# A first attention stage rebuilt as a deeper pipeline of pairs

## The chip, the cores and the metric

The kernel runs on one core of one Trainium2 chip. The core has five engines that run beside each other and wait for one another through semaphores: TensorE (PE in the profile; its weight loads are PEld), VectorE (DVE), ScalarE (ACT), GpSimd (POOL) and SyncE (SP), which here only issues transfers. PE writes its results to PSUM, which DVE and ACT read; everything else lies in SBUF. The metric is the device time of one execution in microseconds (us); a run of this kernel is given by its median.

## The reference

There are two layers. Layer L0, the first stage, treats 64 batches of 64 channels by 256 positions each:

```python
EPS = 1e-5
def _inorm(x):      # over the 256 positions of a channel
    return (x - mean(x)) * rsqrt(var(x) + EPS)
def conv1x1(W, b, x):
    return einsum('oc,bct->bot', W, x) + b[None, :, None]

Mn = conv1x1(Wn, bn, _inorm(x_c))          # 64 x 256 a batch
Mm = conv1x1(Wm, bm, _inorm(x_s))
A  = softmax(einsum('bct,bcs->bts', Mn, Mm), axis=-1)   # 256 x 256 a batch
Ml = conv1x1(Wl, bl, x_s)
Mo = einsum('bcs,bts->bct', Ml, A)
x  = conv1x1(Wo, bo, Mo) + x_c
```

Layer L1 takes this x as 64 batches of 64 tokens of 256 features and runs two blocks of layer norm, cross attention (16 heads of 128, 64 keys and one bias key) and residual, then layer norm, a matrix of 256 by 1024, GELU, a matrix of 1024 by 256 and a residual. All of it is float32.

## The kernel before

The kernel is one program with the order of every engine's work written out by hand. Two batches make a pair: the 64 channels of one lie on partitions 0 to 63, those of the other on 64 to 127. The first stage has 32 pairs (`ZPAIRS`); after it come 128 slots of attention (`super_slot`) and eight blocks of the last layer, which the change leaves as they are.

For each pair i of the first stage the engines do the following.

- SP loads `z_x` and `z_s` (`z_load`) and stores the result `z_o` (`z_store`); between these it issues the weights of the next stage, and the first tokens' load and turn (`turn_out`, `turn_in`).
- DVE takes the statistics (`z_stats`, two BATCH_NORM_STATS2 and two aggregations), POOL forms 1/sqrt(var + EPS) (`z_normalise` of POOL, two small operations) and normalises `z_s` into `z_sn`; DVE normalises `z_x` into `z_xn` (`z_normalise` of DVE).
- PE multiplies both by their weights into bank `ps_pr0` (`z_project_x`, `z_project_s`), and `z_s` by the folded weights of Wl and Wo into `ps_pr1`. ACT moves the results to `z_mn`, `z_mm` (`z_evac_m`) and `z_v` (`z_evac_v`).
- PE forms the logits, 256 by 256 for each batch, as four matmuls of 128 by 256 (`z_logits`). `z_mn` holds a batch's 64 channels with zeros in the other half, so that a matmul over 128 partitions takes one batch alone.
- DVE takes the negated row maximum of each batch (`z_max`), ACT the exponential and its row sum (`z_exp`), DVE the reciprocal and the scaling (`z_probs`).
- PE transposes the probabilities into `ps_c` (`z_transposes`); DVE moves batch 0's to SBUF, ACT batch 1's (`z_ptev`); PE multiplies them by the values into `ps_o0` (`z_values`), and DVE adds the constant and the input (`z_final`).

The order of the pairs is in each engine's loop over i. On PE pair i's logits stand ahead of pair i-1's transposes and values; on ACT pair i-1's `z_ptev` stands between the two exponentials of pair i. `ps_l` (the logits of one pair) is a single buffer, so the logits of pair i+1 wait for the exponentials of pair i. Beside the pairs, DVE does the first layer norm of the next stage in small pieces (`first_stats` and its like, lines 789 to 809), ACT and POOL split four weight pieces into a high and a low part (`Z_SPLITS`, line 109: `split_high`, then `split_low` two pairs later), and at the end ACT prepares the first tokens (`x_high`) and DVE their low part (`x_low`). After the last pair PE begins the next stage with the uses of `PROLOGUE` (line 86): Q 0 to 3, K 0, W 0, K 1 to 3, two PSUM banks in turn.

Of the kernel before, what the change touches and what calls it, by code (L numbers as in the profile page):

```python
# [21 lines left out]
P = 128  # L22
# [14 lines left out]
ZX, ZS = 8, 4  # L37
ZAHEAD = 6
# [62 lines left out]
PROLOGUE_SPLITS = {("Q", 1): ("k", 1), ("Q", 3): ("q", 2), ("K", 3): ("o", 0)}  # L101
# [33 lines left out]
def build(nc, x, ctx, ctx_t, zw, zb, weights, rows, bo, b2, out):  # L135
# [51 lines left out]
    z_w, _ = zs.put("z_w", [P, 4, P])  # L187
# [17 lines left out]
    z_sum, _ = zs.put("z_sum", [P, 2, 2])  # L205
    z_rc, _ = zs.put("z_rc", [P, 2, 2])
# [24 lines left out]
    ps_o = [nc.alloc_psum_tensor(f"ps_o{i}", [P, 512], F32) for i in range(2)]  # L231
# [9 lines left out]
    z_st z_mvd z_eps z_rsd z_norm_x z_norm_s z_s1 z_vmm z_m_ev z_v_ev z_l z_nmx_ok z_exp z_rec z_normd z_t z_pt_ev0 z_pt_ev1 z_pv z_outd  # L241
# [11 lines left out]
    z_pt_ev = [S.z_pt_ev0, S.z_pt_ev1]  # L253
# [23 lines left out]
    with nc.Block() as block:  # L277
# [3 lines left out]
        def _(e):  # L281
# [45 lines left out]
            for k in range(1, ZS):  # L327
                z_load(k)
            load_rows(0)
            load_bo(0)  # L330
            for i in range(ZS, ZAHEAD):
                e.wait_ge(S.z_vmm, i - ZS + 1)
                z_load(i)
            for i in range(ZPAIRS):
                if i == 12:
# [4 lines left out]
                if i == 28:  # L340
# [130 lines left out]
        def _(e):  # L471
            e.memset(ident[:], 0.0).then_inc(S.consts_ok, 1)
            e.memset(pbt_sb[:].bitcast(F32), 0.0).then_inc(S.consts_ok, 1)
# [4 lines left out]
            e.memset(z_mn[:], 0.0).then_inc(S.consts_ok, 1)  # L478
# [803 lines left out]
```

## Time and profile before

| | |
|---|---|
| three runs | 2146.52, 2148.32 and 2149.39 us, median 2148.32 |
| the profiled execution | 2149.39 us, span 2147.6 us |
| busy time | PE 2111.7 us (98%), ACT 1053.9 (49%), DVE 1041.1 (48%), POOL 261.0 (12%) |
| the chain that ended last | PE 94%, DVE 3%, ACT 1% |
| first stage | first logits at 12.71 us, first matmul of Q at 201.71 us |

The span is the time from the first to the last instruction that the profiler shows; the execution's own time is 1.8 us longer. A share of busy time is a mean over stages with different limits: for a change to the first stage the first 200 us count. A row of the timeline gives the start, the duration, the engine, the line, the operation, and in square brackets how long the engine stood idle before it and what released it. A matmul of float32 operands appears as two records, a transpose as one.

### The profile page before, as it was taken

The page shows a single profiled execution, that of the slowest core. Times are in us where ns is not written, and L with a number is a line of the kernel's source. Part 1 is how long each engine was busy: PE and PEld are TensorE (multiplying, and loading weights), DVE is VectorE, ACT ScalarE, POOL GpSimd, SP SyncE. Part 2 cuts the span into 40 slices and gives each one's busy share as a digit, 9 for nine tenths or more (in the row PEclk, how much of TensorE's full clock was granted, in tenths as well). Part 3 has the DMA queues.
Part 4 walks back from the last instruction along what each step waited for, and adds up shares of the span by engine and source line. Part 5 has one row for each costly group of instructions (what it writes and reads, how often), then busy time and mean ns, then how long its engine had stood idle before and what let it go on. Part 6 is the DMA issues. An engine that isn't in the chain of part 4 may idle for free.

```text
span 2147.6 us, 51982 instructions
## 1 busy us (share of the span) xinstructions
PE 2111.7 (98%) x22347; PEld 1820.9 (85%) x22347; DVE 1041.1 (48%) x2124; ACT 1053.9 (49%) x1859; POOL 261.0 (12%) x278
## 2 busy tenths in 40 slices
PE   8999999999999999999999999999999999999999
PEld 6766788888888888888888888888888888888988
DVE  6997444444444444444444343434343434455563
ACT  5776554444444444444544444444444444445654
POOL 4452220000000000001231000000000000011110
PEclk9999999999999999999999999999999999999999
DMA  5422122222222222223422222212121212223432
GB/s 170 140 68 79 19 50 50 50 50 51 50 51 51 51 51 51 51 50 110 122 73 50 50 50 51 51 42 59 41 60 43 57 42 53 58 70 94 136 99 69
DMA packets 447695, 140.16 MB, mean 65 GB/s; under 512 B 383052, under 2 KB 432618, under 8 KB 447466
## 3 DMA queue, kind: packets, MB, share of 16 engines
q1 hardware_dynamic: 447466, 136.83, 25.7%
q8 instruction: 177, 2.90, 0.6%
q14 instruction: 52, 0.43, 0.1%
HBM read 73.83 MB, written 29.36 MB: 48 GB/s over the span
## 4 chain that ended last, share of the span: by engine, by line
PE 94%; DVE 3%; ACT 1%; issue 1%; DMA 1%; SPq 0%; POOL 0%; POOLq 0%; ACTq 0%
PE ps_pr L1060 53%; PE ps_o L1179 17%; PE ps_c L1163 7%; PE ps_l L1148 6%; PE ps_o L1222 4%; PE ps_l L1032 2%; PE ps_o L1052 1%; PE ps_c L1042 1%; DVE z_p L755 1%; DVE g_lo L855 1%; PE ps_pr L1110 1%; DVE z_nmx L747 1%; PE ps_pr L1021 0%; PE ps_pr L1017 0%; PE ps_pr L1024 0%
## 5 line engine op out<-in xcount | busy, mean ns | idle before, releaser
L916 DVE TENSOR_REDUCE small<-ps_l 128x8 f32<-128x520 f32 x128 | 89.4, 699 | 641.6 <-PE ps_l L1148 641.6
L681 ACT ACTIVATE cx_hi<-ps_c 128x512 fp32r<-128x512 f32 x254 | 150.7, 593 | 482.2 <-PE ps_c L1163 482.2
L1179 PE MATMUL ps_o<-w_hi_o,cx_hi 128*128 128x256 f32 x1016 | 288.9, 284 | 0.0
L1179 PE MATMUL ps_o<-w_lo_o,cx_hi 128*128 128x256 f32 x1016 | 287.4, 283 | 0.0
L1179 PE MATMUL ps_o<-w_hi_o,cx_lo 128*128 128x256 f32 x1016 | 287.1, 283 | 0.0
L617 ACT ACTIVATE k_sb<-ps_pr,prm 128x512 f32<-128x512 f32 x256 | 176.3, 689 | 172.9 <-PE ps_pr L1060 172.9
L1060 PE MATMUL ps_pr<-h_hi,w_hi_q 128*128 128x512 f32 x640 | 257.6, 402 | 2.2 <-ACT g_raw L636 2.2
L1060 PE MATMUL ps_pr<-h_lo,w_hi_q 128*128 128x512 f32 x640 | 250.4, 391 | 0.0
L1060 PE MATMUL ps_pr<-h_hi,w_lo_q 128*128 128x512 f32 x640 | 249.5, 390 | 0.0
L613 ACT ACTIVATE q_sb<-ps_pr,prm 128x512 f32<-128x512 f32 x256 | 176.7, 690 | 136.6 <-PE ps_pr L1060 136.6
L621 ACT ACTIVATE v_sb<-ps_pr 128x512 f32<-128x512 f32 x256 | 153.1, 598 | 142.7 <-PE ps_pr L1060 142.7
L1060 PE MATMUL ps_pr<-w_hi_v,c_hi 128*128 128x512 f32 x512 | 206.6, 404 | 0.0
L1179 PEld LDWEIGHTS ps_o<-w_hi_o,cx_hi 128*128 128x128 f32 x1016 | 194.5, 191 | 6.5 <-issue 2.1
L1060 PE MATMUL ps_pr<-w_lo_v,c_hi 128*128 128x512 f32 x512 | 200.0, 391 | 0.0
L1060 PE MATMUL ps_pr<-c_hi,w_hi_k 128*128 128x512 f32 x512 | 199.3, 389 | 0.0
L1060 PE MATMUL ps_pr<-c_hi,w_lo_k 128*128 128x512 f32 x512 | 199.2, 389 | 0.0
L1060 PE MATMUL ps_pr<-c_lo,w_hi_k 128*128 128x512 f32 x512 | 199.2, 389 | 0.0
L1060 PE MATMUL ps_pr<-w_hi_v,c_lo 128*128 128x512 f32 x512 | 199.2, 389 | 0.0
L1179 PEld LDWEIGHTS ps_o<-w_lo_o,cx_hi 128*128 128x128 f32 x1016 | 194.5, 191 | 4.0
L1179 PEld LDWEIGHTS ps_o<-w_hi_o,cx_lo 128*128 128x128 f32 x1016 | 194.4, 191 | 0.0
L910 DVE TENSOR_TENSOR cx_lo<-ps_c,cx_hi 128x512 fp32r<-128x512 f32 x254 | 158.8, 663 | 0.0
L1163 PE MATMUL ps_c<-pt_sb,v_sb 64*64 64x64 f32 x8192 | 148.7, 221 | 0.9 <-DMA pt_sb<-s_sb 0.9
(155 smaller groups left out, 3692.7 us busy)
## 6 DMA issues: line engine op xcount, KB each, us to landing
pt_sb<-s_sb SPq DMA_DIRECT2D x1024, 32.0 KB, 2.0
x_st<-x_scratch SPq DMA_DIRECT2D x41, 512.0 KB, 3.8
x_turned<-x_st SPq DMA_DIRECT2D x68, 128.0 KB, 2.9
x_t<-x_turned SPq DMA_DIRECT2D x17, 512.0 KB, 3.8
ct_st<-ctx_t SPq DMA_DIRECT2D x16, 512.0 KB, 4.0
x_scratch<-x_st SPq DMA_DIRECT2D x16, 512.0 KB, 3.0
w_raw_q<-weights SPq DMA_DIRECT2D x12, 512.0 KB, 4.8
z_x<-x SPq DMA_DIRECT2D x32, 128.0 KB, 2.2
```

Of the source, the lines that this page charges most:

```text
L613: e.activation(q_sb[:, place(idx), :], ps_pr[bank][:], ACT.Identity, bias=parameter(0, layer)[:, head:head + 1]).then_inc(S.q_ev, 1)
L617: e.activation(k_sb[:, idx % HG, :, 0:Q], ps_pr[bank][:].rearrange("p (a c) -> p a c", c=Q), ACT.Identity, bias=parameter(1, layer)[:, hea ...
L621: e.activation(v_sb[:, idx % PAIRS, :], ps_pr[bank][:], ACT.Copy).then_inc(S.v_ev, 1)
L681: e.activation(by_batch(context(U)[0], b), ps_c[b][:].rearrange("p (s q) -> p s q", q=Q), ACT.Copy).then_inc(S.cxhi_done, 1)
L910: e.tensor_tensor(lo, ps_c[b][:].rearrange("p (s q) -> p s q", q=Q), hi.bitcast(F32), ALU.subtract).then_inc(S.cxlo_done, 1)
L916: e.reduce_max(four(mx), logits, AX.X).then_inc(S.max_done, 1)
L1032: ins = e.matmul(ps_l[:, b, 256 * tc:256 * tc + 256], z_mn[:, b, P * tc:P * tc + P], z_mm[:], start=True, stop=True)
L1060: ins = e.matmul(dst, a, b, start=(n == 0), stop=(n == len(terms) - 1))
L1148: ins = e.matmul(ps_l[64 * b:64 * b + 64, i, KEYS * j:KEYS * j + KEYS], q_sb[:, place(HG * n + j), t:t + Q], k_sb[:, j, 2 * (p0 + i) + b, ...
L1163: ins = e.matmul(ps_c[b][64 * c:64 * c + 64, o:o + Q], v_sb[r, p0 + i, k:k + 64], pt_sb[r, HG * i + hh, :], start=True, stop=True, skip_gr ...
L1179: ins = e.matmul(ps_o[ph][:, D * i:D * i + D], a[:, i, P * hh:P * hh + P], b[:, hg, D * hh:D * hh + D], start=(hg == 0 and i == 0 and hh = ...
L1222: ins = e.matmul(ps_o[p // 2][:, D * (p % 2):D * (p % 2) + D], g[:, j, t], w, start=(j == 0 and n == 0), stop=(j == FT - 1 and n == 2))
```

## The change

Logits. `z_mn` and `z_mm` are double buffers without zeros. A batch's logits are computed from its 64 partitions alone, in tiles of 64 by 64: the batch picks the half of the rows, a half of the positions picks the half of the columns. Values. The sums over positions are split by halves of the partitions as well, again as tiles of 64 by 64, in two parts: part 0 opens both banks of `ps_o`, part 1 adds the other half. Both parts of a pair stand around a later pair's logits.

Depth. Pair i+2 is projected in iteration i, pair i-1 transposed, pair i-2 multiplied by its values. `z_s` has six buffers and loads run eight pairs ahead. ACT moves both transposes (`z_ptev`), right behind both exponentials. DVE scales a pair's probabilities in one TENSOR_TENSOR of 128 by 1024, with the reciprocals read as a broadcast. POOL normalises `z_x` as well, from pair 2 on.

Ends. SP loads the folded weights' sources (`z_w`) first; POOL makes `ident` first. The first tokens are turned four pairs earlier, `x_high` stands in pair 29, `x_low` in pair 31, and the values of the last two pairs stand between the Q uses of the next stage.

```diff
@@ SP
-            z_load(0)
             for r in halves:
                 e.dma_start(z_w[r, :, r], zw.rearrange("n p c -> p n c")).then_inc(S.z_wld, 16)
+            z_load(0)
...
@@ POOL
+                if i >= 2:
+                    e.tensor_scalar(z_xn[:], z_x[:, i % ZX, :], z_mv[:, par, 0, 0:1], z_rs[:, par, 0:1], ALU.subtract, ALU.mult).then_inc(S.z_norm_x, 1)
...
-                if i - 2 in Z_SPLITS:
-                    split_low(*Z_SPLITS[i - 2], 0)
+                if i - 4 in Z_SPLITS:
+                    split_low(*Z_SPLITS[i - 4], 0)
@@ ACT
             def z_ptev(i):
-                e.wait_ge(S.z_t, i * 2 + 2)
-                e.activation(z_pt[:, 1].rearrange("p a t -> p (a t)"), ps_c[1][:], ACT.Copy).then_inc(S.z_pt_ev1, 1)
+                ge(e, S.z_pv, i)
+                for b in range(2):
+                    e.wait_ge(S.z_t, i * 2 + (b + 1))
+                    e.activation(z_pt[:, b].rearrange("p a t -> p (a t)"), ps_c[b][:], ACT.Copy).then_inc(S.z_pt_ev, 1)
...
-                for b in range(2):
-                    r = slice(64 * b, 64 * b + 64)
-                    e.activation(z_mn[r, b, :], ps_pr[0][r, 0:256], ACT.Identity, bias=z_b[r, 0:1])
-                e.activation(z_mm[:], ps_pr[0][:, 256:512], ACT.Identity, bias=z_b[:, 1:2]).then_inc(S.z_m_ev, 1)
+                ge(e, S.z_l, i - 1)
+                e.activation(z_mn[:, i % 2, :], ps_pr[0][:, 0:256], ACT.Identity, bias=z_b[:, 0:1])
+                e.activation(z_mm[:, i % 2, :], ps_pr[0][:, 256:512], ACT.Identity, bias=z_b[:, 1:2]).then_inc(S.z_m_ev, 1)
...
             for i in range(ZPAIRS):
+                if i == 0:
+                    z_evac_m(1)
                 z_exp(i, 0)
+                z_exp(i, 1)
                 if i > 0:
                     z_ptev(i - 1)
-                if i + 1 < ZPAIRS:
-                    z_evac_m(i + 1)
-                z_exp(i, 1)
-                if i + 1 < ZPAIRS:
-                    z_evac_v(i + 1)
+                if i + 2 < ZPAIRS:
+                    z_evac_m(i + 2)
+                z_evac_v(i)
...
+                if i == 29:
+                    x_high(0)
@@ DVE
-            def z_probs(i, b):
...
-                for tc in range(2):
-                    ins = e.tensor_scalar(z_p[:, par, b, tc, :], z_p[:, par, b, tc, :], z_rc[:, b, tc:tc + 1], None, ALU.mult)
-                ins.then_inc(S.z_normd, 1)
+            def z_probs(i):
+                e.wait_ge(S.z_exp, i * 2 + 2)
+                e.reciprocal(z_rc[:], z_sum[:]).then_inc(S.z_rec, 1)
+                e.wait_ge(S.z_rec, i + 1)
+                e.tensor_tensor(z_p[:, i % 2], z_p[:, i % 2], z_rc[:].unsqueeze(2).to_broadcast([P, 4, D]), ALU.mult).then_inc(S.z_normd, 1)
...
                 z_max(i, 0)
-                if i > 0:
-                    z_probs(i - 1, 1)
                 z_max(i, 1)
-                if i > 0:
-                    z_ptev(i - 1)
-                if i + 2 < ZPAIRS:
-                    z_stats(i + 2)
-                z_probs(i, 0)
-                if i > 0:
-                    z_final(i - 1)
-                if i + 2 < ZPAIRS:
-                    z_normalise(i + 2)
+                if i + 3 < ZPAIRS:
+                    z_stats(i + 3)
+                if i > 1:
+                    z_final(i - 2)
+                if i == ZPAIRS - 1:
+                    x_low(0)
+                z_probs(i)
@@ PE
+            def z_logits(i):
+                e.wait_ge(S.z_m_ev, i + 1)
+                ge(e, S.z_exp, i * 2)
+                for tc in range(2):
+                    for c in range(2):
+                        for b, r in enumerate(halves):
+                            t = P * tc + 64 * c
+                            ins = e.matmul(ps_l[halves[c], b, 256 * tc:256 * tc + 256], z_mn[r, i % 2, t:t + 64], z_mm[r, i % 2, :],
+                                           start=True, stop=True, skip_group_check=True)
+                ins.then_inc(S.z_l, 1)
...
+            def z_values(i, part):
+                if part == 0:
+                    e.wait_ge(S.z_pt_ev, i * 2 + 2)
+                    e.wait_ge(S.z_v_ev, i + 1)
+                    ge(e, S.z_outd, i)
+                else:
+                    e.wait_ge(S.z_pv0, i + 1)
+                for sc in range(2):
+                    for b in range(2):
+                        for n, r in enumerate(halves):
+                            k = n ^ part
+                            ins = e.matmul(ps_o[k][halves[b], 0:P], z_v[r, i % 2, sc, 64 * b:64 * b + 64], z_pt[r, b, sc, P * k:P * k + P],
+                                           start=(part == 0 and sc == 0), stop=(part == 1 and sc == 1), skip_group_check=True)
+                ins.then_inc(S.z_pv if part else S.z_pv0, 1)
...
+            for n, use in enumerate(PROLOGUE):
+                if n == 0:
+                    e.wait_ge(S.z_m_ev, ZPAIRS)
+                if n == 1:
+                    e.wait_ge(S.z_v_ev, ZPAIRS)
+                if n == 2:
+                    z_values(ZPAIRS - 2, 0)
+                    z_transposes(ZPAIRS - 1)
+                    z_values(ZPAIRS - 2, 1)
+                if n == 4:
+                    z_values(ZPAIRS - 1, 0)
+                    z_values(ZPAIRS - 1, 1)
                 project(use)
```

The order on PE in one iteration of the settled stage, before (L1032 logits, L1017 and L1021 projections, L1042 transposes, L1024 value weights, L1052 values):

```order
L1032 MATMUL ps_l<-z_mm,z_mn 128x256 x4
L1017 MATMUL ps_pr<-z_xn,z_wt 128x256
L1042 MATMUL ps_c<-ident,z_p 128x128 x8
L1021 MATMUL ps_pr<-z_sn,z_wt 128x256
L1024 MATMUL ps_pr<-z_wt,z_s 128x128 x2
L1052 MATMUL ps_o<-z_pt,z_v 64x256 x4
```

and of the changed kernel (L1069 values, L1036 logits, L1053 transposes, L1024 and L1026 projections, L1043 value weights):

```order
L1069 MATMUL ps_o<-z_pt,z_v 64x128 x8
L1036 MATMUL ps_l<-z_mm,z_mn 64x256 x8
L1069 MATMUL ps_o<-z_pt,z_v 64x128 x8
L1053 MATMUL ps_c<-ident,z_p 128x128 x8
L1024 MATMUL ps_pr<-z_xn,z_wt 128x256
L1026 MATMUL ps_pr<-z_sn,z_wt 128x256
L1043 MATMUL ps_pr<-z_wt,z_s 128x128 x2
```

The values of pair i-2 moved from the end of the iteration to both sides of the logits of pair i; their first half now stands ahead of the logits.

The order on ACT in one iteration, before (L568 exponential, L586 values, L574 transposes, L580 and L581 projections):

```order
L568 ACTIVATE z_p,z_sum<-ps_l,z_nmx 128x256 x2
L574 ACTIVATE z_pt<-ps_c 128x512
L580 ACTIVATE z_mn<-ps_pr,z_b 64x256 x2
L581 ACTIVATE z_mm<-ps_pr,z_b 128x256
L568 ACTIVATE z_p,z_sum<-ps_l,z_nmx 128x256 x2
L586 ACTIVATE z_v<-ps_pr 128x256
```

and of the changed kernel (L575 exponential, L583 transposes, L588 and L589 projections, L594 values):

```order
L575 ACTIVATE z_p,z_sum<-ps_l,z_nmx 128x256 x4
L583 ACTIVATE z_pt<-ps_c 128x512 x2
L588 ACTIVATE z_mn<-ps_pr,z_b 128x256
L589 ACTIVATE z_mm<-ps_pr,z_b 128x256
L594 ACTIVATE z_v<-ps_pr 128x256
```

All four exponentials of pair i now stand together, ahead of both copies of pair i-1's transposes. With the waits of PE above it follows that PE's values of pair i-1, and behind them the logits of pair i+1, come after the exponentials of pair i and after those two copies.

## Rows read from the trace of the kernel before

**Rows 1.** Windows, one stretch: length, busy us and instructions by engine, granted clock, DMA.

```profile
100.00:150.00 50.00, 43.98 (x262) 33.74 (x263) 47.97 (x132) 34.62 (x107) 26.69 (x29) 1.00 0.21 66
```

**Rows 2.** Timeline, weight loads ahead of the logits of pairs 2, 11, 12, 31.

```profile
24.95 0.73 PEld L1032 LDWEIGHTS ps_l<-z_mm,z_mn 128*128 128x128 f32 x4
...
73.27 0.73 PEld L1032 LDWEIGHTS ps_l<-z_mm,z_mn 128*128 128x128 f32 x4 [0.48 <-ACT z_mm L581]
...
80.66 0.73 PEld L1032 LDWEIGHTS ps_l<-z_mm,z_mn 128*128 128x128 f32 x4 [0.48 <-ACT z_mm L581]
...
192.57 0.73 PEld L1032 LDWEIGHTS ps_l<-z_mm,z_mn 128*128 128x128 f32 x4 [0.48 <-ACT z_mm L581]
```

**Rows 3.** Chain that ended last, one iteration: start, us, engine, tile, line.

```profile
104.42 2.04 PE ps_l L1032 x8
106.89 1.03 PE ps_c L1042 x8
...
108.81 1.09 PE ps_o L1052 x8
```

**Rows 4.** Timeline, ACT: an exponential and what follows two; a transposes' copy, what follows.

```profile
104.27 0.47 ACT L568 ACTIVATE z_p<-ps_l,z_nmx 128x256 f32<-128x256 f32 x1
...
105.16 0.39 ACT L586 ACTIVATE z_v<-ps_pr 128x256 f32<-128x256 f32 x1
...
22.98 0.60 ACT L574 ACTIVATE z_pt<-ps_c 128x512 f32<-128x512 f32 x1 [0.47 <-PE ps_c L1042]
23.47 0.94 ACT L580 ACTIVATE z_mn<-ps_pr,z_b 64x256 f32<-64x256 f32 x2
```

**Rows 5.** Groups of instructions up to 220 us, by form: busy us, mean ns.

```profile
L747 DVE TENSOR_REDUCE z_nmx<-ps_l 128x2 f32<-128x512 f32 x64 | 43.7, 683 | 8.8 <-PE ps_l L1032 8.5
L492 POOL TENSOR_SCALAR z_sn<-z_s,z_mv,z_rs 128x256 f32<-128x256 f32 x32 | 43.3, 1354 | 4.9 <-PE ps_pr L1021 1.5
L766 DVE SCALAR_TENSOR_TENSOR z_o<-ps_o,z_c,z_x 128x256 f32<-128x256 f32 x32 | 15.2, 476 | 2.3 <-PE ps_o L1052 2.3
L803 DVE TENSOR_SCALAR x_st<-x_st,mv,rstd 128x256 f32<-128x256 f32 x4 | 2.3, 568 | 0.0
L813 DVE TENSOR_TENSOR h_lo<-h_raw,h_hi 128x1024 fp32r<-128x1024 f32 x1 | 1.2, 1224 | 0.2 <-ACT h_hi L651 0.2
```

**Rows 6.** Chain that ended last, 1000 to 1045 us: the next stage's values.

```profile
1005.04 1.09 PE ps_c L1163 x64
```

**Rows 7.** Timeline, DVE: a pair's statistics, and what follows its aggregation.

```profile
84.36 0.42 DVE L733 BATCH_NORM_STATS2 z_st<-z_x 128x6 f32<-128x256 f32 x1
...
85.30 0.13 DVE L752 RECIPROCAL z_rc<-z_sum 128x2 f32<-128x2 f32 x1
```

**Rows 8.** Timeline, DVE and POOL operations that read SBUF at one time, and alone.

```profile
75.24 2.70 DVE L755 TENSOR_SCALAR z_p<-z_p,z_rc 128x256 f32<-128x256 f32 x2
...
259.91 2.40 POOL L514 TENSOR_TENSOR w_lo_v<-w_raw_v,w_hi_v 128x1024 fp32r<-128x1024 f32 x1
...
261.40 0.94 DVE L930 TENSOR_TENSOR pb_sb<-s_sb,small 128x8 f32<-128x8 f32 x1
...
245.95 0.17 DVE L930 TENSOR_TENSOR pb_sb<-s_sb,small 128x8 f32<-128x8 f32 x1
```

**Rows 9.** Chain that ended last, the stage's end; then PE's first K from the timeline.

```profile
197.41 1.41 ACT h_raw L648 x2
198.84 1.06 ACT h_hi L651
...
201.78 7.04 PE ps_pr L1060 x30
...
207.29 0.39 PE L1060 MATMUL ps_pr<-c_hi,w_hi_k 128*128 128x512 f32 x1
```

**Rows 10.** Timeline, SP's queue at the start.

```profile
0.72 0.39 SPq L294 DMA_DIRECT2D z_x<-x  x1
...
1.63 1.41 SPq L324 DMA_DIRECT2D z_w<-zw  x2
```

More of the change, by code:

```diff
@@ L36 @@
 ZPAIRS = BATCH // 2
-ZX, ZS = 8, 4
-ZAHEAD = 6
+ZX, ZS, ZL = 8, 6, 4
+ZAHEAD = 8
 ALL = LAYERS * BLOCKS
@@ L186, in build @@
     zs = Space(nc, shared_at)
-    z_w, _ = zs.put("z_w", [P, 4, P])
     z_wt, _ = zs.put("z_wt", [P, 4, P])
@@ L230, in build @@
     ps_c = [nc.alloc_psum_tensor(f"ps_c{i}", [P, 512], F32) for i in range(2)]
-    ps_o = [nc.alloc_psum_tensor(f"ps_o{i}", [P, 512], F32) for i in range(2)]
+    ps_oo = nc.alloc_psum_tensor("ps_o", [P, 2, 512], F32)
+    ps_o = [ps_oo[:, i, :] for i in range(2)]
     scr = nc.dram_tensor("x_scratch", (3 * BLOCKS, TOK, D), F32, kind="Internal").ap()
@@ L324, in _ @@
                 e.dma_start(z_w[r, :, r], zw.rearrange("n p c -> p n c")).then_inc(S.z_wld, 16)
+            z_load(0)
             for r in halves:
                 e.dma_start(z_b[r, :], zb).then_inc(S.z_bld, 16)
-            for k in range(1, ZS):
+            for k in range(1, ZL):
                 z_load(k)
@@ L330, in _ @@
             load_bo(0)
-            for i in range(ZS, ZAHEAD):
-                e.wait_ge(S.z_vmm, i - ZS + 1)
+            for i in range(ZL, ZAHEAD):
+                e.wait_ge(S.z_mvd, i - ZL + 1)
+                if i >= ZS:
+                    e.wait_ge(S.z_vmm, i - ZS + 1)
                 z_load(i)
             for i in range(ZPAIRS):
-                if i == 12:
+                if i == 10:
                     for k in range(2):
@@ L855, in gelu_low @@
                 e.tensor_tensor(g_lo[:, j, :], g_raw[:, j % 4, :], g_hi[:, j, :].bitcast(F32), ALU.subtract).then_inc(S.m_glo, 1)
-            z_stats(0)
-            z_stats(1)
-            z_normalise(0)
-            z_normalise(1)
+            for i in range(2):
+                z_stats(i)
+                z_normalise(i)
+            z_stats(2)
             e.wait_ge(S.z_bias, 1)
@@ L1025, in z_project_s, with z_transposes @@
                 ins.then_inc(S.z_vmm, 1)
-            def z_logits(i):
-                e.wait_ge(S.z_m_ev, i + 1)
+            def z_transposes(i):
+                e.wait_ge(S.z_normd, i + 1)
                 for b in range(2):
-                    ge(e, S.z_exp, i * 2 + (b - 1))
-                    for tc in range(2):
-                        ins = e.matmul(ps_l[:, b, 256 * tc:256 * tc + 256], z_mn[:, b, P * tc:P * tc + P], z_mm[:], start=True, stop=True)
-                    ins.then_inc(S.z_l, 1)
-            def z_transposes(i):
-                for b in range(2):
-                    e.wait_ge(S.z_normd, i * 2 + (b + 1))
-                    ge(e, z_pt_ev[b], i)
+                    ge(e, S.z_pt_ev, i * 2 + (b - 1))
                     for sc in range(2):
```

150 lines of the change are left out of this document (68 added, 82 removed).

## The prediction

> **What bounds the stage now.** I first took the windows by stage. In 100 to 150 us PE is busy 43.98 of 50 us and DVE 47.97 [rows 1], so two engines are close to full; granted clock 1.00, so the clock explains nothing. Next, where the logits of each pair begin. From pair 2 (24.95) to pair 11 (73.27) nine iterations take 48.32 us, 5.37 each [rows 2]. From pair 2 to pair 31 (192.57) it is 167.62 for 29, so 167.62 - 29 x 5.37 = 11.9 us were lost in single iterations; from pair 11 to 12 it took 7.39, so 2.02 of it there. Then the chain of waits. In a settled iteration it runs over PE alone: logits 2.04, transposes 1.03, values 1.09, the projections between and behind them [rows 3]. PE was the bound of an iteration; other engines bounded the lost ones.
>
> **What the change does to an iteration.** It takes work from PE and DVE. But in the order of the changed kernel I look first for a loop, a piece of work that must follow itself one iteration later, since a loop sets the period however idle the engines are. There is one: ACT's four exponentials of pair i, then ACT's two copies of pair i-1's transposes, then on PE part 0 of pair i-1's values, behind it the logits of pair i+1, then DVE's first maximum, then the exponentials of pair i+1. Before, copies and values of a pair did not stand between the exponentials of one pair and the logits of the next. Its length:
>
> Exponentials: two with their sums take 0.89 from start to the next instruction (105.16 - 104.27), so four take 1.78 [rows 4]. Copies: the second begins 0.49 behind the first (23.47 - 22.98) and lasts 0.60: 1.09 [rows 4].
>
> Value part 0 and logits: the projection between logits and transposes takes 106.89 - 104.42 - 2.04 = 0.43 for two records of 256 columns [rows 3], 0.213 a record, so 0.107 for 128 columns and 0.053 for 64. The next stage's values are 64 records of 64 columns in tiles of 64 by 64 and take 1.09 [rows 6]; four abreast they would need 16 x 0.053 = 0.85, one behind the other 3.4. So four do run abreast, and 0.24 is entry and drain. The old values (8 records of 256, two abreast: 0.85 of 1.09 [rows 3]) have the same 0.24. New: value part 0 is 16 records, 4 x 0.107 = 0.43; logits 16 records, 4 x 0.213 = 0.85. With 0.24 once (the logits follow at once) 1.52; paid twice 1.76.
>
> First maximum 0.68 [rows 5]. Three hand-overs between engines, estimated 0.04 each: DVE took over 0.03 after POOL's end at 262.31 [rows 8].
>
> Sum 1.78 + 1.09 + 1.52 + 0.68 + 0.12 = 5.19, or 5.43 with the second 0.24. I take the middle, 5.30, against 5.37: the period hardly moves although each engine has less to do. Ends for the range: 5.00 (part of the 0.24 and of the hand-overs overlapped; without any it would be 4.83) and 5.60 (0.24 paid at part 1's wait and at the change of tile form too).
>
> Does an engine need more than 5.30? PE: the 1.0 saved at the logits is about what bounded it, less one more 0.24; about 4.6. ACT: 1.78 + 1.09 and three evacuations of 0.47, 0.47 and 0.39: 4.2. DVE: two maxima 1.37, statistics 0.94 (84.36 to 85.30) [rows 7], the output 0.48, a reciprocal of an estimated 0.2, and the scaling. No row shows it; the nearest is a two-input operation of the same 128 by 1024, 1.22 [rows 5], against four scalings before in about 1.25, so this edit itself is worth nothing. DVE 4.2. POOL gains a second normalisation, 1.35 like its first [rows 5]; 3.8 with its two small operations. All fit: the loop decides. 29 x (5.37 - 5.30) = **2.0 us** gained.
>
> **The port.** On the chip's rows a DVE operation with two SBUF inputs waits for POOL: L930 took 0.94 instead of 0.17, and ended at 262.34, when POOL's operation of 259.91 had ended at 262.31 [rows 8]. The old scalings waited too: 2.70 for two [rows 8]. So the scaling can wait for one of POOL's normalisations and these for it. In the order of an iteration, counted from the end of the logits, the scaling is due at about 3.0 (maxima, statistics, output, reciprocal); POOL's normalisations are due after the aggregation (2.4) and two small operations, at about 3.6. The scaling then comes first, ends at 4.25, and POOL's two end at 1.65 of the next iteration, when PE asks for them at 1.6 to 2.0. It just fits, so I cost it at nothing; its cover is the 1.0 by which DVE is ahead of the loop.
> The Trainium skill, "SBUF — State Buffer", section "Who interferes with whom", says that a DVE operation with two SBUF inputs contends with a GpSimd operation that reads SBUF, each holding the shared port for its whole length; it speaks against this change, which makes both longer, and the trace agrees (0.94 against 0.17). By that rule the port is held 1.22 + 2 x 1.35 and POOL's small operations a pair, less than a period; rival 3 is what follows if the order is unlucky.
>
> **The lost iterations.** Before 11.9 us. After: each of four weight splits on POOL (2.4 us, 259.91 as an example [rows 8]) delays POOL's next normalisations; POOL ends them about 1.7 late, PE has about 0.9 spare, so 0.75 each, 3.0 together (ends 0 and 2.02 each). The first tokens' normalisation, 0.57 [rows 5] and a turn of nearly that length, stands ahead of the maximum in pairs 20 to 24, just when POOL holds the port: about 1.0 each, less in the first and last, 3.5 (ends 0 and 6). `x_high`, 1.41 + 1.06 [rows 9], stands in pair 29 against ACT's 1.1 idle: 1.4. The weights' high parts (about 1.1) fit in that idle time. Sum 7.9; gained **4.0 us**. The deeper loads cost nothing: they are issued some two iterations before they are read.
>
> **The ends.** At the start `z_w` moves from behind pair 0's loads to the queue's head, 1.63 - 0.72 = 0.9 us earlier [rows 10], and with it the folded weights that PE's first projection awaits. I take **0.9** (ends 0 and 1.9, if DVE's new order of the first two pairs helps too). At the end, from the beginning of pair 31's logits to the first K, it was 207.29 - 192.57 = 14.72 [rows 2, 9], `x_high` and `x_low` within it. After: logits 0.85 + 0.24; DVE's two maxima, output and `x_low` (1.22 [rows 5]) 3.06, PE idle at its end; Q 0 and 1, six matmuls each of 7.04 / 30 = 0.235 [rows 9], 2.82; part 0, transposes, part 1 of pairs 30 and 31: 0.67 + 1.03 + 0.67; Q 2 and 3 2.82; both parts of pair 31 1.34. Sum 13.5; gained **1.2 us**. The Q work is not saved, only moved over waits.
>
> **Sum.** 2.0 + 4.0 + 0.9 + 1.2 = 8.1 us off the profiled execution's 2149.4 (span 2147.6 and 1.8 around it): 2141.3. That execution lies 1.1 above the median of the runs, so **2140 us**. What follows the stage is bound by PE and shifts as a whole.
>
> **Rivals.**
> 1. The loop is near its floor, 4.83: a handed-over set begins while the last one drains. For it speaks that PE's records of different tiles overlap in the trace; against, that each awaited set has shown its 0.24. 29 x 0.47 = 13.6 more: 2126.
> 2. The 0.24 is paid at each set, period 5.55: 29 x 0.25 = 7.3 less: 2147, no change that can be told. For it speaks that every set behind a wait shows it [rows 3, 6]. "TensorEngine Tiling (Array Packing)" of the Trainium skill, "Key Properties", says that a change of tiling mode drains the engine. By it each iteration pays twice, in and out of the 64 by 64 form; the 0.24 of L1163, which stands between other forms, agrees.
> 3. Slower: the port. If the scaling is late by more than the 1.0 of cover, DVE becomes the loop. It must then wait for both normalisations, 2 x 1.35, on top of 4.3: period 7.0, 29 x 1.7 = 49 more: 2189. One wait alone gives 5.65 and 2150. For it speaks that POOL's two stand directly behind one another; against, that L930 got the port between two POOL operations [rows 8], and the order above.
> 4. The tiles don't do what they say: two abreast instead of four, 0.43 + 0.85 more in the loop, 29 x 1.28 = 37: 2177. Against it stands L1163.
>
> **Chances.** Forecast 0.58 (its own range 2135 to 2146), rival 1 0.12, rival 2 0.17, rival 3 0.09, rival 4 0.04. The range: the period's ends move the time by 29 x 0.30 = 8.7 either way, the lost iterations by about 5, the start by 1; not all at once: 2126 to 2151. About 0.2%, 4.3 us, is what a measurement of this kernel tells from no change. Faster: all but a little of the forecast, rival 1, a little of rival 2: 0.70. Same 0.17, slower 0.13.
>
> **What would show it.** In the changed profile the logits of pairs 3 to 9 should begin 5.2 to 5.4 apart, and ACT's first exponential should wait for the maximum about 1.1 a pair, PE's value part 0 for the copies: that is the loop. If instead PE, ACT or DVE is busy through and the period is under 5, the loop is wrong. Logits over 1.3 for 16 records would mean fewer tiles abreast; a scaling over 1.4 in most pairs, the port. First K should begin near 199.

## The result and the profile after

| | before | changed |
|---|---|---|
| median of 8 runs | 2147.6 us (2145.9 to 2150.2) | 2141.06 us (2138.78 to 2142.55) |
| ratio | | 0.9966, 95% interval 0.9956 to 0.9976 |
| the profiled execution, span | 2149.39, 2147.6 | 2138.78, 2137.0 |
| busy time | PE 2111.7, DVE 1041.1, ACT 1053.9, POOL 261.0 | PE 2081.5, DVE 1006.2, ACT 1048.9, POOL 312.1 |
| the chain that ended last | PE 94%, DVE 3%, ACT 1% | PE 91%, POOL 3%, ACT 2%, DVE 2% |
| first K | 207.29 | 195.07 |

The change is worth 6.5 to 7.3 us, 0.3%; 2140 was predicted. The total is close, but several steps of the sum missed in opposite directions, as the traces show.

A row of the windows gives the stretch and its length, then busy time and number of instructions of PE, PEld, DVE, ACT and POOL, then the granted clock, the DMA share and GB/s. For the changed kernel and the stretch of [rows 1]:

```profile
100.00:150.00 50.00, 42.15 (x608) 33.25 (x600) 41.57 (x96) 38.04 (x122) 46.52 (x43) 1.00 0.26 75
```

DVE fell from 47.97 to 41.57 and POOL is the fullest engine. Still neither sets the pace. One iteration in the timeline of the changed kernel, the rows of the loop alone:

```profile
159.92 0.47 ACT L575 ACTIVATE z_p<-ps_l,z_nmx 128x256 f32<-128x256 f32 x1 [0.42 <-DVE z_nmx L761]
...
161.74 1.10 ACT L583 ACTIVATE z_pt<-ps_c 128x512 f32<-128x512 f32 x2
...
162.89 0.67 PE L1069 MATMUL ps_o<-z_pt,z_v 64*64 64x128 f32 x16 [0.99 <-ACT z_pt L583]
...
163.37 1.04 PE L1036 MATMUL ps_l<-z_mm,z_mn 64*64 64x256 f32 x16
...
164.49 1.29 DVE L761 TENSOR_REDUCE z_nmx<-ps_l 128x2 f32<-128x512 f32 x2 [1.15 <-PE ps_l L1036]
...
165.21 0.47 ACT L575 ACTIVATE z_p<-ps_l,z_nmx 128x256 f32<-128x256 f32 x1 [1.37 <-DVE z_nmx L761]
...
168.66 1.04 PE L1036 MATMUL ps_l<-z_mm,z_mn 64*64 64x256 f32 x16
```

All three engines of the loop wait in it: PE 0.99 for the copies, DVE 1.15 for the logits, ACT 1.37 for the maximum. From the first exponential of one pair to that of the next it is 165.21 - 159.92 = 5.29. Its pieces: exponentials 1.82, copies with hand-over 1.15, value part 0 until the logits begin 0.48, logits with hand-over 1.12, first maximum with hand-over 0.72. The 16 logits behind part 0 take 1.04, and part 0 only 0.48: the entry of 0.24 is paid once for the two sets.

Where the 10.6 us between the two profiled executions come from, by the starts of the logits and the first K, each against the term of the sum that it answers to:

| | predicted gain | in the traces |
|---|---|---|
| period, 29 iterations [rows 2] | 2.0 | 5.37 to 5.287: 2.4 |
| lost iterations | 4.0 (11.9 to 7.9) | 11.9 to 3.3: 8.6 |
| start (pair 2's logits 24.95 to 24.02) | 0.9 | 0.9 |
| end (pair 31's logits to first K, 14.72 to 14.40) [rows 2, 9] | 1.2 | 0.3 |
| first K | 8.1 | 12.2 |
| from there to the end of the program | 0 | -1.6 |

The 5.37 of the first line holds one longer iteration, pair 2 to 3 with 5.49; the others up to pair 11 take 5.355. Counted from these, the period gained 29 x 0.068 = 2.0, as predicted, and the lost iterations fell from 12.3 to 3.3. The sum of the two lines is the same.

After the last iteration (6.72), the one from pair 2 to pair 3 is the longest: in pair 2 DVE's evacuation of the parameters stands ahead of its maximum. The logits of the two pairs in the timeline, 6.43 apart, and what DVE does between them:

```profile
24.02 1.04 PE L1036 MATMUL ps_l<-z_mm,z_mn 64*64 64x256 f32 x16
...
25.76 0.25 DVE L833 COPY prm<-ps_o 128x84 f32<-128x84 f32 x1 [1.79 <-PE ps_o L1116]
...
26.28 1.28 DVE L761 TENSOR_REDUCE z_nmx<-ps_l 128x2 f32<-128x512 f32 x2
...
30.45 1.04 PE L1036 MATMUL ps_l<-z_mm,z_mn 64*64 64x256 f32 x16
```

The first stage gained half as much again as predicted, and part of it is lost again. The experiments follow these two facts.

### The profile page after: what moved, and what is told of

It is laid out like the page before. It is cut to its first block, busy times and chain, and to the rows that moved or that the text cites. A ratio compares the mean times of both kernels' runs of the same rounds, so it can differ in the third digit from the quotient of the medians.

```text
span 2137.0 us, 53985 instructions
## 1 busy us (share of the span) xinstructions
PE 2081.5 (97%) x23371; PEld 1799.6 (84%) x23371; DVE 1006.2 (47%) x1934; ACT 1048.9 (49%) x1859; POOL 312.1 (15%) x307
## 4 chain that ended last, share of the span: by engine, by line
PE 91%; POOL 3%; ACT 2%; DVE 2%; issue 1%; SPq 0%; DMA 0%; ACTq 0%; POOLq 0%; DVEq 0%
PE ps_pr L1077 53%; PE ps_o L1205 17%; PE ps_c L1189 7%; PE ps_l L1174 6%; PE ps_o L1248 4%; ACT z_p L575 1%; PE ps_l L1036 1%; DVE g_lo L863 1%; PE ps_o L1069 1%; POOL z_xn L497 1%; DVE z_nmx L761 1%; POOL z_sn L498 1%; ACT z_pt L583 1%; PE ps_pr L1127 1%; POOL z_rs L493 0%
```

## The experiments

Ratios are to runs of the kernel before on the same chip. The edits are shown in part.

**Breaking the loop.** PE's logits move ahead of both value parts, so that copies and values no longer stand between the exponentials of one pair and the logits of the next.

```diff
@@ PE
             for i in range(ZPAIRS):
-                if i > 1:
-                    z_values(i - 2, 0)
                 z_logits(i)
                 if i > 1:
+                    z_values(i - 2, 0)
                     z_values(i - 2, 1)
```

> Only PE's order differs from the changed kernel: the logits of pair i now stand ahead of both value parts of pair i-2, so ACT's copies and value part 0 no longer stand between the exponentials of one pair and the logits of the next. Loop theory: the loop shrinks from 5.29 to exponentials 1.8 + logits 1.04 + first maximum 0.68 + hand-overs, 3.7, and the engines decide: PE 4.30 of work a pair in the changed kernel plus about 0.25 for the wait between the two value parts, which the logits covered; ACT 3.92, DVE 4.13, POOL 4.12. Period 4.6 (4.4 to 4.9) instead of 5.287, 29 x 0.69 = 20 us. PE then has no spare, so the four weight splits on POOL cost again, 1.2 to 1.8 each: 5 to 7 back. Time about 2127 us (2120 to 2133). Rival, contention: POOL and DVE, each held up by the other (z_xn 1.77 instead of 1.23), or PE's switches of tile form set the period, and it stays above 5.1: 2137 to 2143 us. In the profile: logits 4.6 apart and ACT not waiting for the maximum by the loop theory; logits still 5.2 or more apart by the rival.

Measured: 2128.24 us, ratio 0.9901 (0.9886 to 0.9916). Its timeline, one iteration:

```profile
43.96 1.09 PE L1036 MATMUL ps_l<-z_mm,z_mn 64*64 64x256 f32 x16
...
45.58 0.42 PEld L1069 LDWEIGHTS ps_o<-z_pt,z_v 64*64 64x64 f32 x16 [0.33 <-PE ps_o L1069]
45.85 0.47 ACT L575 ACTIVATE z_p<-ps_l,z_nmx 128x256 f32<-128x256 f32 x1 [0.64 <-DVE z_nmx L761]
...
48.51 1.09 PE L1036 MATMUL ps_l<-z_mm,z_mn 64*64 64x256 f32 x16
```

The logits are 4.55 apart with the same instructions: the loop, and no engine, set 5.29. In a settled pair PE now waits for no other engine. And the iterations behind a weight split are 6.67 to 6.75 long, 2.1 to 2.2 over the period, where in the changed kernel three of them are 0.15 over it and the fourth 0.31.

**The two suspects of the port rival.** First `z_x` normalised by DVE again, behind the scaling; then the scaling as four TENSOR_SCALARs again.

```diff
@@ POOL (first kernel)
-                if i >= 2:
+                if i == 2:
                     e.tensor_scalar(z_xn[:], z_x[:, i % ZX, :], z_mv[:, par, 0, 0:1], z_rs[:, par, 0:1], ALU.subtract, ALU.mult).then_inc(S.z_norm_x, 1)
@@ DVE (first kernel)
                 z_probs(i)
+                if i + 3 < ZPAIRS:
+                    z_normalise(i + 3)
@@ DVE (second kernel)
-                e.tensor_tensor(z_p[:, i % 2], z_p[:, i % 2], z_rc[:].unsqueeze(2).to_broadcast([P, 4, D]), ALU.mult).then_inc(S.z_normd, 1)
+                for n in range(4):
+                    ins = e.tensor_scalar(z_p[:, i % 2, n, :], z_p[:, i % 2, n, :], z_rc[:, n:n + 1], None, ALU.mult)
+                ins.then_inc(S.z_normd, 1)
```

> The changed kernel with z_x normalised by DVE again (0.41 us a pair, behind the scaling), which undoes one part of the change; POOL loses 1.77 of its 4.12 a pair. Loop theory: DVE waits 1.16 a pair in the changed kernel and takes the 0.41 from that, the loop over exponentials, copies, value part 0, logits and maximum stays 5.29, and the four splits' 0.15 each go: 0 to 1 us less, ratio to the kernel before 0.996 to 0.997. Rival, the port: z_xn on POOL and the scaling on DVE hold each other up and set the period; then it falls by the 0.55 by which POOL's normalisation is lengthened, 29 x 0.55 = 16 us, ratio 0.989. Or DVE, nearly full, becomes the bound: period over 5.4, ratio over 0.998.

> The changed kernel with the scaling of the probabilities as four TENSOR_SCALARs again, as before, instead of one TENSOR_TENSOR of 1.22 us. Loop theory: four of about 0.31 take the same time, lie on no wait of the loop, and the period stays 5.29 and the ratio to the kernel before 0.996 to 0.997. Without a second SBUF input on DVE, POOL's normalisation should fall from 1.77 to 1.23; since POOL is not waited for in a settled pair this gives nothing. Port theory: it gives 0.3 to 0.5 a pair, 9 to 16 us.

Measured: 2139.82 us, ratio 0.9958 (0.9941 to 0.9975), and 2140.58 us, ratio 0.9960 (0.9945 to 0.9974). The logits of two pairs that lie 20 iterations apart, with three splits between them, in the timeline of the second kernel (of the first they begin at 43.69 and 149.43):

```profile
43.68 1.04 PE L1038 MATMUL ps_l<-z_mm,z_mn 64*64 64x256 f32 x16
...
149.43 1.04 PE L1038 MATMUL ps_l<-z_mm,z_mn 64*64 64x256 f32 x16
```

105.75 / 20 = 5.29 in both, and no split costs anything any more. With the scaling in four, POOL's normalisation of `z_x` did fall, from 1.77 to 1.35 (1.23 was expected), and it gave nothing to the period; with `z_x` on DVE, POOL's normalisation of `z_s` rose to 1.94 in most pairs, and it cost nothing. Off the loop these waits are free here, and the port theory of the period falls.

**The end of the stage.** The changed kernel does the first tokens' three ACT operations in a row in pair 29; here `first_high` does one each in pairs 27, 28 and 29.

```diff
@@ ACT
-                if i == 29:
-                    x_high(0)
+                if i in (27, 28, 29):
+                    first_high(i - 27)
```

> The changed kernel with the three ACT operations of the first tokens (0.79, 0.78, 1.06 us) placed one each in pairs 27, 28 and 29 instead of all three in pair 29. ACT waits 1.37 for the maximum in every pair, so each operation alone fits. Theory one: the three in a row made pair 31 late by 1.43 us and left PE idle for 2.86, after which the granted clock was 0.50 from 180 to 182.4 us and value part 0 with the logits took 3.0 instead of 1.5; without the late copies PE does not idle that long and the clock stays: 1.43 + 1.35 = 2.8 us less, first K at 192.4 instead of 195.1, 2138.3 us. Theory two: PE idles long in the last pairs anyway, since nothing is left to project, and the clock falls as before: 1.4 less, first K at 193.7, 2139.7 us.

Measured: 2139.15 us, ratio 0.9952 (0.9937 to 0.9966). Against the changed kernel's 0.9966 the intervals overlap, so the traces decide. The changed kernel, timeline and windows:

```profile
174.24 1.57 ACT L657 ACTIVATE h_raw<-x_t,prm 128x512 f32<-128x512 f32 x2
...
175.85 1.06 ACT L660 ACTIVATE h_hi<-h_raw 128x1024 fp32r<-128x1024 f32 x1
...
179.76 1.13 PE L1069 MATMUL ps_o<-z_pt,z_v 64*64 64x128 f32 x16 [2.86 <-ACT z_pt L583]
...
180.67 1.93 PE L1036 MATMUL ps_l<-z_mm,z_mn 64*64 64x256 f32 x16
```

```profile
175.00:180.00 5.00, 2.14 (x32) 1.78 (x28) 2.88 (x5) 4.95 (x14) 0.00 (x0) 0.91 0.07 26
180.00:182.40 2.40, 2.40 (x36) 1.69 (x36) 0.20 (x1) 0.00 (x0) 0.00 (x0) 0.50 0.03 7
```

With the operations spread, the same place:

```profile
181.46 0.67 PE L1080 MATMUL ps_o<-z_pt,z_v 64*64 64x128 f32 x16 [1.85 <-ACT z_pt L583]
181.95 1.04 PE L1047 MATMUL ps_l<-z_mm,z_mn 64*64 64x256 f32 x16
```

```profile
180.00:182.00 2.00, 0.54 (x20) 0.54 (x24) 1.41 (x2) 1.69 (x5) 0.00 (x0) 1.00 0.19 66
182.00:186.00 4.00, 2.90 (x52) 2.29 (x41) 2.90 (x6) 2.21 (x9) 0.00 (x0) 1.00 0.11 38
```

In the changed kernel PE idled 2.86 us behind the late copies, and then ran at granted clock 0.50 (1.2 GHz, the lower level): part 0 took 1.13 instead of 0.67, the logits 1.93 instead of 1.04. With the operations spread it idled 1.85 and the clock was 1.00. From pair 31's logits to the first K it is 195.47 - 181.95 = 13.52 instead of 14.40, and pair 31 comes 5.29 behind pair 30 instead of 6.72: 0.9 and 1.4, 2.3 us together. Of the 1.4, 0.4 is the clock as well: from part 0 to the logits it is 180.67 - 179.76 = 0.91 in the changed kernel and 0.49 in this one. So 1.0 is for the shorter wait (2.86 to 1.85), and 1.3 for the clock. (That the first K is no earlier than the changed kernel's comes from the start of the program, below.)

The 1.0 is the work of the edit. That the 1.3 is the edit's work too is not shown, for another trace speaks against it. In the kernel with `z_x` on DVE the three operations stand in a row, PE idles just as long at the same place, and the clock stays 1.00:

```profile
181.67 0.67 PE L1071 MATMUL ps_o<-z_pt,z_v 64*64 64x128 f32 x16 [2.86 <-ACT z_pt L583]
```

```profile
180.00:184.00 4.00, 2.33 (x52) 1.91 (x53) 2.13 (x4) 1.90 (x8) 0.00 (x0) 1.00 0.02 4
```

There pair 31 comes 6.30 behind pair 30, 1.0 over the period, and from its logits to the first K it takes 13.50, without any spreading. Of the four kernels with this idle time of 2.86 three were granted 0.50 behind it, and one 1.00; and the kernel with the logits first got the lower clock there behind 1.96. So 1.3 is what the lower clock costs at this place, nearly the 1.35 of theory one, whose 1.43 for the lateness held 0.4 of it already; what decides whether it comes stays open.

**What is given back in the last layer.** Both kernels with one edit: the addition of the bias to the residual moves from POOL to DVE, into each block of the last layer.

```diff
@@ POOL
             for b in range(BLOCKS):
-                m_residual(b + 1)
@@ DVE
+                m_residual(b + 1)
                 e.wait_ge(S.m_res, b + 1)
```

> The changed kernel with the last layer's addition of the bias to the residual (L559 on POOL, 2.4 us, eight of them) on DVE, where it stands while PE multiplies. Theory of the give-back: the first attention stage of the changed kernel ends 12.0 us earlier than before, but the runs differ by 6.5 only, because in the last layer this POOL operation meets DVE's last two low parts of the GELU (2.38 instead of 0.69 us for one) and PE waits for these; whether the two meet changes with when the residual's transfer lands. In the profiled execution all seven blocks of the changed kernel take 22.9 to 24.2 us against 22.4 without a meeting, 8.3 in all. Without the meetings 2130 us (2128 to 2134), and the blocks 22.4 apart. Rival: the blocks wait for something else (transfers, ACT), and the time stays within 2 us of the changed kernel's 2141.

> The same edit in the kernel before. Theory of the give-back: the profiled execution before had 5.7 us of such meetings, so 2143 us (2140 to 2145), and the difference between this kernel and the changed kernel with the same edit is the first stage's own gain, 11 to 13 us, instead of 6.5. Rival: the gain of the first stage is given back elsewhere, and the two with the edit are 6 to 8 apart like the two without.

Measured: 2133.02 us, ratio 0.9921 (0.9904 to 0.9938), and 2144.62 us, ratio 0.9973 (0.9964 to 0.9982). They are 11.6 apart, and both lie in their expected range. A block of the changed kernel, and the same block of the kernel before:

```profile
1980.31 2.38 POOL L559 TENSOR_TENSOR x_st<-x_st,b_bc 128x1024 f32<-128x1024 f32 x1 [13.30 <-DMA x_st<-x_scratch]
...
1980.87 2.38 DVE L863 TENSOR_TENSOR g_lo<-g_raw,g_hi 128x512 fp32r<-128x512 f32 x1 [0.67 <-ACT g_hi L649]
...
1983.30 0.38 PE L1248 MATMUL ps_o<-w_hi_q,g_hi 128*128 128x256 f32 x1 [1.35 <-DVE g_lo L863]
```

```profile
1994.02 0.69 DVE L855 TENSOR_TENSOR g_lo<-g_raw,g_hi 128x512 fp32r<-128x512 f32 x1 [0.67 <-ACT g_hi L640]
...
1994.84 2.40 POOL L553 TENSOR_TENSOR x_st<-x_st,b_bc 128x1024 f32<-128x1024 f32 x1 [12.85 <-DMA x_st<-x_scratch]
```

Before, POOL's addition comes 0.13 us after DVE's last low part in this block; after, both run at the same time, each with two inputs from SBUF, DVE's operation lasts 2.38 instead of 0.69, and PE waits 1.35. From the first to the eighth of these matrices it takes 2132.61 - 1969.95 = 162.66 in the profiled execution before and 2121.99 - 1956.79 = 165.20 in the changed one; with the edit 157.01 in both. So meetings cost 5.65 before and 8.2 after; the change loses 2.5 of the first stage's gain here, and with the edit nothing. What shifts the two against each other is seen one step earlier: the store of the last tokens ahead of this layer takes 4.64 and 5.11 us until the next load on its queue is issued in the two executions of the kernel before, and 2.76 to 2.79 in all ten of the changed loop and its variants:

```profile
1969.87 0.36 SPq L357 DMA_DIRECT2D x_scratch<-x_st  x1
1974.51 0.36 SPq L450 DMA_DIRECT2D x_st<-x_scratch  x1
```

```profile
1956.71 0.36 SPq L363 DMA_DIRECT2D x_scratch<-x_st  x1
1959.49 0.36 SPq L456 DMA_DIRECT2D x_st<-x_scratch  x1
```

The residual of the changed kernel is thereby 1.8 us earlier against PE's matrices (its first addition begins 6.5 behind the first matrix instead of 8.3), and meets the low parts from the second block on; before, it did so from the fourth. Why the store itself is faster is open.

**Adding the edits up.** The logits first, the spread operations and the residual on DVE together; then the same with DVE normalising `z_x` of the pairs behind a split:

```diff
@@ POOL
-                if i >= 2:
+                if i >= 2 and i - 5 not in Z_SPLITS:
                     e.tensor_scalar(z_xn[:], z_x[:, i % ZX, :], z_mv[:, par, 0, 0:1], z_rs[:, par, 0:1], ALU.subtract, ALU.mult).then_inc(S.z_norm_x, 1)
@@ DVE
                 z_probs(i)
+                if i - 2 in Z_SPLITS:
+                    z_normalise(i + 3)
```

> The changed kernel with three edits tried one by one: the logits ahead of both value parts, the first tokens' three ACT operations spread over pairs 27 to 29, and the last layer's residual addition on DVE. If the causes are independent their gains add: from 2128.2 with the logits first, 8.2 for the seven meetings in the last layer (165.4 us from its first to its last matrix by the GELU, against 157.2 without), and 1.2 to 2 for the end of the first stage (pair 31 late by 1.16, first K 15.0 after pair 31's logits instead of 13.5), less 0.7 because ACT waits only 0.63 a pair now: 2118 us (2116 to 2120). If one gain hides another, over 2121.

> As the kernel with three edits, and DVE normalises z_x of the four pairs (15, 19, 23, 27) that stand behind a weight split on POOL. Theory of the spare: with the logits first PE no longer waits in each pair, so the 2.35 us of a split come through as 2.1; in the changed kernel POOL's 1.17 and PE's 0.99 of idle time took them up all but 0.15. Taking 1.78 off POOL just behind a split leaves 2.35 - 1.78 - 0.43 = 0.14 late: 4 x 1.9 = 7.6 us less than with three edits, 2110.5 us (2109 to 2114), and the iterations behind a split at 4.55 to 4.75. Rival: the splits cost because the operation holds up DVE's scaling on the port, whatever POOL has left to do; then they keep 1.5 or more, and the time stays above 2115.

Measured: 2118.16 us, ratio 0.9857 (0.9842 to 0.9871): the gains add. And 2117.8 us, ratio 0.9855 (0.9840 to 0.9870): a miss, the iterations behind a split still take 6.3 to 7.05. The timeline behind a split shows its rival at work:

```profile
74.23 2.36 POOL L520 TENSOR_TENSOR w_lo_q<-w_raw_q,w_hi_q 128x1024 fp32r<-128x1024 f32 x1
75.07 2.60 DVE L772 TENSOR_TENSOR z_p<-z_p,z_rc 128x1024 f32<-128x1024 f32 x1
...
76.55 1.21 POOL L491 TENSOR_SCALAR z_rs<-z_mv 128x2 f32<-128x2 f32 x1
...
78.60 0.41 DVE L762 TENSOR_SCALAR z_xn<-z_x,z_mv,z_rs 128x256 f32<-128x256 f32 x1 [0.93 <-POOL z_rs L493]
```

The scaling lasts until 77.67, 1.08 after the split's end at 76.59, and POOL's operation on 2 columns lasts 1.21 instead of 0.23, until the scaling has ended. So the split is paid twice, once on each engine. So the next kernel also has the scaling in four (the edit shown above):

> As the kernel with four edits, and the scaling as four TENSOR_SCALARs (one SBUF tensor and a column each) instead of one TENSOR_TENSOR. Port theory, the rival of the last run: a split costs because POOL's 2.35 us and DVE's scaling hold each other up (the scaling 2.60 instead of 1.23 behind a split, then POOL's small operation 1.21 instead of 0.23), and POOL's normalisations start late by it, whoever does z_x. Without a second SBUF input on DVE neither waits; the iterations behind a split take 4.55 to 4.8, 4 x 1.8 = 7.2 us less than with four edits, 2110.5 us (2109 to 2113). If the split costs by POOL's length alone, or the scaling still waits, the iterations stay above 6 and the time above 2116.

Measured: **2111.12 us, ratio 0.9822 (0.9808 to 0.9837)**, the fastest of all, 36.5 to 39 us under the kernel before and some 30 under the changed one. The time was met, the mechanism in part only: the iterations behind a split take 5.2 to 5.8, not under 4.8.

```profile
73.89 2.36 POOL L520 TENSOR_TENSOR w_lo_q<-w_raw_q,w_hi_q 128x1024 fp32r<-128x1024 f32 x1
74.99 2.20 DVE L773 TENSOR_SCALAR z_p<-z_p,z_rc 128x256 f32<-128x256 f32 x4
...
76.23 0.26 POOL L491 TENSOR_SCALAR z_rs<-z_mv 128x2 f32<-128x2 f32 x1
```

The four TENSOR_SCALARs beside the split took 2.20 instead of the usual 1.36, so they are held as well, against the expectation; [rows 8] of the kernel before had shown it already, with 2.70 for two. But POOL's small operation is not held (0.26).

**Covering the wait between the value parts.** As the last kernel, with PE's transposes between the two parts:

```diff
@@ PE
                 z_logits(i)
                 if i > 1:
                     z_values(i - 2, 0)
-                    z_values(i - 2, 1)
...
                     z_transposes(i - 1)
+                if i > 1:
+                    z_values(i - 2, 1)
```

> As the kernel with five edits, and PE's transposes of pair i-1 stand between the two value parts of pair i-2 (logits, part 0, transposes, part 1). With the parts in a row PE's weight loads stand idle 0.33 us between them in every pair, since part 1 waits for part 0. If that wait is what PE's 4.55 holds beyond its 4.30, the period falls to 4.25 to 4.35; DVE, 4.27 a pair with the four scalings, is then as full as PE, and the first tokens' pieces on it cost 2 to 4 us more: 2106 us (2103 to 2109). Rival: each change of tile form costs PE as much as the wait that it covers, and the period stays at 4.5 or more: 2110 or above.

Measured: 2114.37 us, ratio 0.9838 (0.9821 to 0.9854): the rival came true. The period is 4.59, not 4.3.

```profile
50.88 0.86 PEld L1069 LDWEIGHTS ps_c<-ident,z_p 128*128 128x128 f32 x8 [0.17 <-issue]
...
51.90 0.42 PEld L1085 LDWEIGHTS ps_o<-z_pt,z_v 64*64 64x64 f32 x16 [0.17 <-issue]
...
52.50 0.30 PEld L1040 LDWEIGHTS ps_pr<-z_xn,z_wt 128*128 128x128 f32 x2 [0.17 <-issue]
```

The weight loads stand still for 0.17 at each of these three changes between 64 by 64 and 128 by 128 (a fourth, into the logits, is the same in both kernels); with the parts in a row it was one such 0.17 and 0.33 at the wait: 0.51 against 0.50. The Trainium skill, "TensorEngine Tiling (Array Packing)", section "Key Properties", says that a change of the tiling mode drains the engine; the trace agrees, with 0.17 at each.

## Why the prediction was right or wrong

**The loop: right, its last decimals by luck.** The period was put at 5.30 and is 5.287; PE waits 0.99 for the copies, ACT 1.37 for the maximum (1.1 was said). The 5.30 was the middle between two sums, 5.19 with one entry of 0.24 and 5.43 with two. The trace has one entry, so the lower sum was the right one; the missing 0.10 is in the exponentials (1.82 for 1.78) and in hand-overs longer than 0.04 (copies 1.15 with theirs, part 0 and logits 1.60). That the loop, and not POOL, DVE or PE, sets it is shown by three runs: 4.55 with the loop broken, 5.29 with either engine relieved. Value part 0 and logits were put at 1.52 and take 1.52; rival 2 (entry paid at each set) and rival 4 (two tiles abreast) are refuted by the 1.04 of the logits. Of rival 1 nothing came.

**The port: right in a settled pair.** The order was as predicted: the scaling comes first and keeps its 1.22 in nearly all pairs, and POOL's normalisation of `z_x` waits for its end (1.77 against 1.23). POOL's two end about 1.2 into the next iteration instead of 1.65, since each takes 1.23 and not 1.35; PE asks later. Rival 3 did not come.

**The lost iterations: the mis-sized term.** 7.9 were predicted, 3.3 came. For the splits the step was "POOL ends them about 1.7 late, PE has about 0.9 spare, so 0.75 each". The lateness was about right; the spare was too small. POOL's `z_sn` behind the first split ends at 87.13, 1.55 later than 5.29 behind the one before (80.29):

```profile
79.07 1.22 POOL L498 TENSOR_SCALAR z_sn<-z_s,z_mv,z_rs 128x256 f32<-128x256 f32 x1
80.26 2.36 POOL L520 TENSOR_TENSOR w_lo_q<-w_raw_q,w_hi_q 128x1024 fp32r<-128x1024 f32 x1
82.59 1.20 POOL L491 TENSOR_SCALAR z_rs<-z_mv 128x2 f32<-128x2 f32 x1
...
85.91 1.22 POOL L498 TENSOR_SCALAR z_sn<-z_s,z_mv,z_rs 128x256 f32<-128x256 f32 x1
```

PE's projection of it began at 80.80 one iteration earlier, so PE asks at 80.80 + 5.29 = 86.09, 0.51 after it would have been ready, and then has its 0.99 of waiting: 1.55 - 0.51 - 0.99 leaves 0.05, measured 0.15. With the spare gone (logits first) the same splits cost 2.1 again, as they had cost 2.02 before. The first tokens' work was put at 3.5 and cost 0.16: the one iteration that it lengthened is 0.31 over the period, of which 0.15 is a split's. Its normalisations take 0.40 to 0.41 instead of 0.57 and lie in the time in which DVE waits for the logits anyway (1.15 a pair). `x_high` was put at 1.4, and pair 31 is 1.4 late, but in part by chance: 1.0 of it is `x_high`, as in the kernel with `z_x` on DVE, and 0.4 the lower clock. The parameters' evacuation in pair 2 cost 1.1 and was not in the list. Together 0.6, 0.16, 1.4 and 1.1 are the 3.3.

**The end: missed by the clock.** 13.5 was predicted and 14.40 came, at granted clock 0.50; in the two kernels that kept 1.00 there it is 13.52 and 13.50. The prediction priced the lateness of pair 31 and counted no time at the lower clock, which cost 0.9 here and 0.4 in the iteration before.

**"What follows the stage shifts as a whole": wrong.** The last layer gave 2.5 us back. Between the first K and it another 0.9 was won, and it goes with the clock: some 16 us ahead of the last layer PE idles for 2.21 in both kernels, and behind it the granted clock is 0.50 before (1953.2 to 1956.5 us) and 1.00 in the changed kernel. The seven traces with such a stretch there take 1762.7 to 1763.4 us from the first K to the last layer's first matrix, the five without 1761.6 to 1762.1.

```profile
1953.31 0.79 PE L1060 MATMUL ps_pr<-h_hi,w_hi_q 128*128 128x512 f32 x1 [2.21 <-ACT g_raw L636]
```

```profile
1941.27 0.50 PE L1077 MATMUL ps_pr<-h_hi,w_hi_q 128*128 128x512 f32 x1 [2.21 <-ACT g_raw L645]
```

By the two kernels with the residual on DVE, so without the meetings in the last layer, the change is worth 11.6. About 5 of it does not show in the medians of the pair without the edit. The meetings account for 2.5 of these. The other 2.4 is as much as the kernel before itself differs between the two measurements: 2150.04 beside the kernels with the residual on DVE, 2147.60 beside the changed kernel. No trace shows where that lies.

**The start: met by luck of this execution.** Four kernels with the changed loop (the spread operations, the residual on DVE, and the two of the port) show pair 4's logits at 38.39 to 38.45, the profiled execution of the changed kernel at 35.73; up to there the first two of the four have the same instructions as the changed kernel. Pair 2's logits, which gained the predicted 0.9 in the changed kernel, begin in the four at 25.45 to 26.12, later than the 24.95 before. The windows differ in the clock; the changed kernel, then the one with spread operations, which also had 0.81 and 0.84 from 15 to 20 and 20 to 25 us:

```profile
30.00:40.00 10.00, 8.56 (x128) 7.13 (x128) 7.36 (x19) 7.25 (x26) 7.40 (x8) 1.00 0.86 265
```

```profile
30.00:40.00 10.00, 7.98 (x113) 6.28 (x114) 6.29 (x15) 6.43 (x21) 7.16 (x8) 0.83 0.64 195
```

So the profiled execution, the fastest of the eight, is 2.7 us better off at the start than others of this loop, and its 10.6 overstate the change. The Trainium skill, "TensorE: Matmul & The Clock Gate", section "What's actually happening", says that the number of matmuls at the lower clock varies from run to run of one kernel. The traces fit that: 2.7 us here, with the same instructions, and with an idle time of PE of 1.47 near 16 us and one of 2.05 near 30 us in each. What decides it in a given run stays open; both traces of the kernel before showed 1.00 from 20 to 50 us.

The 2140 is therefore met by luck, with two errors that nearly cancel: 4.1 too little for the first stage, against a give-back and a slower start that were not in the sum.

## What to carry over

Before counting what an edit takes from each engine, look for the loop: the work that must follow itself one iteration later. It set the period here while all engines idled, and moving two lines of PE's order was worth more than the whole change. Idle time that such a loop leaves is a cushion that takes up stalls elsewhere, so price a stall against all the spare on its way (here 0.51 and 0.99), and expect it back when the loop is broken. A gain early in a program can change which transfers and operations meet much later; where the medians and the profiled pair disagree, compare stage by stage, and look at the granted clock of each stage before a difference is put down to an edit.

## What was not expected of the hardware

- A TENSOR_SCALAR on DVE, with one SBUF tensor as its input, is held by POOL too. In the kernel with the scaling in four, the four take 1.36 beside POOL's normalisation (which takes 1.34 instead of 1.23) and 1.14 in pair 31, where POOL does nothing; beside the split they took 2.20 in the kernel with five edits.

```profile
164.01 1.36 DVE L768 TENSOR_SCALAR z_p<-z_p,z_rc 128x256 f32<-128x256 f32 x4
...
187.50 1.14 DVE L768 TENSOR_SCALAR z_p<-z_p,z_rc 128x256 f32<-128x256 f32 x4
```

The Trainium skill, "SBUF — State Buffer", section "Who interferes with whom", counts tensor_scalar among the operations that can take the shared ports in some modes; the 1.36 and the 2.20 agree with it.

- A POOL operation on 2 columns can last as long as a DVE operation of 1024: 1.21 instead of 0.23 behind the split.
- The same idle time of PE at the same place was followed by either clock: 2.86 us by 0.50 in three kernels and by 1.00 in one, 2.21 us by 0.50 before and by 1.00 in the changed kernel. The lower clock cost 1.3 us at the end of the first stage.
